# A third chunk with two scans in the edge loop, and one scan left behind it

## What was changed

`TWO_SCANS` gets the chunk 30, which so holds the scans 28 and 29; chunk 31 then gets scan 30. That scan needs the columns that `place` writes in slot 2 of chunk 31, so for a chunk that scans the one right ahead of it `scan_slots()` spreads the pieces over the slots 3 to 11. Behind the loop only scan 31 is left; the store of scan 30, whose slot would be the one after the last, is issued by ACT right behind the last `evacuate`.

```diff
-TWO_SCANS = (12, 20)
+TWO_SCANS = (12, 20, 30)
+PLACED_AT = 3
+LEFT = 1
...
         mine = [(s, p) for s in scans_of(c) for p in PIECES]
+        late = PLACED_AT if scans_of(c) == [c - 1] else 0
         for k, piece in enumerate(mine):
-            at[piece] = (c - ALL_DMA) * NB + k * NB // len(mine)
+            at[piece] = (c - ALL_DMA) * NB + late + k * (NB - late) // len(mine)
...
             evacuate(SLOTS - 1)
-            for s in range(CHUNKS - 2, CHUNKS):
+            store(CHUNKS - LEFT - 1, (CHUNKS - LEFT - 1) % 2)
+            for s in range(CHUNKS - LEFT, CHUNKS):
                 starts(s, s % 2)
                 weigh(s, s % 2)
                 keep_max(s, s % 2)
...
-            for s in range(CHUNKS - 2, CHUNKS):
+            for s in range(CHUNKS - LEFT, CHUNKS):
                 for p in PIECES:
                     scan_piece(s, s % 2, s % RING, p)
```

## What the kernel has to compute

```python
e = leaky_relu(a_src[src] + a_dst[dst], negative_slope=0.2)
e_max = segment_max(e, dst, num_segments=M)
ee = exp(e - e_max[dst])
denom = segment_sum(ee, dst, num_segments=M)
alpha = ee / (denom[dst] + 1e-16)
agg = segment_sum(h[src] * alpha[:, :, None], dst, num_segments=M)
...
hh = gelu(x @ W1[ei] + b1[ei], approximate=False)
out = out + g[..., None] * (hh @ W2[ei] + b2[ei])
```

## Where the time went without the edit

| | us |
|---|---|
| runs (3) | 3586.31 to 3594.53, median 3591.81 |
| the profiled execution | 3591.55 |
| its span in the trace | 3589.6 |
| edge loop, first to last matmul of L1616 | 1640.9 to 3310.9 |
| behind the loop to the end of scan 31 | 3310.9 to 3345.4 |
| first reading of the last stage on POOL | 3363.4 |

### Profiler output for the unedited kernel

How to read it: one execution, slowest core, us unless ns; L and a number is a source line. 1 busy time by engine, 2 the same in 40 slices (tenths; PEclk the granted TensorE clock), 3 DMA queues, 4 the chain that set the end, 5 groups by cost and what they waited for, 6 DMA issues and landing times. The chain is left out here.

```text
span 3589.6 us, 45496 instructions
## 1 busy us (share of the span) xinstructions
PE 3061.1 (85%) x14516; PEld 2406.8 (67%) x14516; DVE 2569.3 (72%) x5236; ACT 1992.2 (55%) x5712; POOL 2437.2 (68%) x2116
## 2 busy tenths in 40 slices
PE   5999999998748899867999999999999999998000
PEld 4777777776646677655777777777777777777000
DVE  6999998886736665534567777877778777777477
ACT  4778778775334555534555555555555555554034
POOL 4657657654287858857777777777777777776473
PEclk9999999999669999988999999999999999999555
DMA  3000000011121211112122322323232232331433
GB/s 107 18 15 30 30 15 30 29 30 36 70 70 41 51 45 34 28 25 77 46 66 84 89 61 78 94 63 87 86 84 71 77 85 60 89 86 38 156 111 80
DMA packets 157938, 221.86 MB, mean 62 GB/s; under 512 B 92195, under 2 KB 124386, under 8 KB 149666
## 3 DMA queue, kind: packets, MB, share of 16 engines
q10 hardware_dynamic: 23184, 121.65, 9.5%
q1 hardware_dynamic: 81042, 78.22, 7.0%
q0 software_dynamic: 53504, 19.60, 4.6%
HBM read 128.27 MB, written 72.63 MB: 56 GB/s over the span
## 5 line engine op out<-in xcount | busy, mean ns | idle before, releaser
L1554 POOL DMA_INDIRECT gathered<-scratch_node_src,gather_index x1280 | 1253.7, 979 | 405.5 <-issue 389.8
L1616 PE MATMUL rows_ps<-table_plane,window_hot 128*128 128x512 f32 x6144 | 1485.4, 400 | 29.5 <-ACT quarter_rows L1721 22.2
L1616 PEld LDWEIGHTS rows_ps<-table_plane,window_hot 128*128 128x128 f32 x6144 | 1152.1, 189 | 357.8 <-issue 62.4
L449 PE MATMUL conv_out<-conv_in,w_conv 128*128 128x512 f32 x3600 | 872.3, 405 | 64.5 <-DVE conv_in L209 39.2
L449 PEld LDWEIGHTS conv_out<-conv_in,w_conv 128*128 128x128 f32 x3600 | 684.5, 190 | 251.4 <-issue 66.8
L1668 ACT ACTIVATE near_squared<-source_rows,window_rows 128x256 f32<-128x256 f32 x768 | 348.6, 502 | 458.2 <-PE rows_ps L1616 457.8
L1802 DVE TENSOR_SCALAR window_hot<-source_rows,window_rows 128x256 fp32r<-128x256 f32 x768 | 250.9, 368 | 300.9 <-PE rows_ps L1616 299.5
L1817 DVE COPY_PREDICATED rows_ps<-window_bits,rows_ps 128x512 f32<-128x512 int32 (+1 forms) x768 | 427.4, 557 | 17.9 <-PE rows_ps L1616 4.7
L278 DVE TENSOR_TENSOR keys<-keys 128x1024 f32<-128x1024 f32 x232 | 350.0, 1549 | 39.4 <-DMA keys<-keys 36.5
L623 POOL TENSOR_TENSOR stat<-stat,minus_half 128x8 f32<-128x8 f32 x64 | 132.0, 2062 | 333.4 <-ACT stat L542 333.4
L1671 ACT ACTIVATE window_hot<-near_squared,one_column 128x512 fp32r<-128x512 f32 x384 | 277.6, 723 | 12.5
(11 more groups left out here) (342 smaller groups left out, 4292.2 us busy)
## 6 DMA issues: line engine op xcount, KB each, us to landing
source_rows<-scratch_src_rows ACTq DMA_DIRECT2D x32, 1536.0 KB, 7.7
scratch_edge_state<-state ACTq DMA_DIRECT2D x32, 768.0 KB
gathered<-scratch_node_src,gather_index POOLq DMA_INDIRECT x1280
scratch_expert_out<-expert_out ACTq DMA_DIRECT2D x16, 1024.0 KB, 3.9
ring<-gathered SPq DMA_DIRECT2D x32, 400.0 KB
x_raw<-in_x_dram ACTq DMA_DIRECT2D x16, 768.0 KB, 4.0
scratch_res<-normed ACTq DMA_DIRECT2D x16, 512.0 KB, 2.6
res_group<-scratch_res SPq DMA_DIRECT2D x16, 512.0 KB
```

What stands on the lines that cost most here:

```text
L449: m = nc.tensor.matmul(out[:, bank, :].rearrange("p (b j) -> p b j", j=J), wt(a), src[par][:, b, :, dd, kh:kh + J], start=(i == 0 and q == ...
L1554: pool.indirect_dma_start(stage[par][:, f, :], None, d["node_src"], off(ap=idx[par][:, f:f + 1], axis=0))\
L1616: m = mm(gps[b % 2][:, t, :], pick_hot[b % 2][:, k, 128 * t:128 * t + 128], planes[plane][:, k, :, :].rearrange("p h c -> p (h c)"), start ...
```

## A guess before measuring

PE's matmuls were taken to bound the loop's ordinary chunks, and a chain of DVE scans the stretch behind it. -16.3 (tail) + 7.9 (chunk 30) + 0.6 (chunk 31) = -7.8 us, from 3591.55 to 3583.8; range 3579.5 to 3588.5.

## Measured

The edit hardly moved the run time (-0.24%).

| | before | after |
|---|---|---|
| median of 15 runs, us | 3589.43 | 3581.69 |
| lowest to highest | 3586.31 to 3594.53 | 3579.81 to 3586.89 |
| profiled execution, span | 3589.6 | 3580.1 |
| chunk 30 | 51.63 | 58.45 |
| last pick of the loop to end of the last scan | 34.5 | 18.2 |

The ratio of after to before is 0.9976, with a 95% interval of 0.9969 to 0.9983: 8.6 us (0.24%) faster, between 6.1 and 11.1. The medians differ by 7.7. The changed kernel has one more run on another chip (e11): 3581.51 against 3592.05, ratio 0.9974 (0.9965 to 0.9983).

A forecast was written before the change was run, and what follows sets the result against it.

The forecast's parts named there:

- Part 1: Behind the loop: scan 30 and most of the wait ahead of scan 31 go, saving 16.3 us (15.5 to 17.0).
- Part 2: Chunk 30, now with scans 28 and 29: two PE gaps, each with a clock drop, cost 7.9 us (6.4 to 9.5).
- Gap 1: PE's first idle time in chunk 30, around slot 2: 3.47 us in chunk 12, corrected for expert steps to 2.8.
- Gap 2: PE's second idle time in chunk 30, around slot 8: 2.90 us in chunk 12, corrected to 2.1.
- the correction for the table load: Chunk 30 has no Gelu between its scans, so its second Exp needs no table load: 0.8 us off Gap 2.
- can't save more: The limit on Gap 2's saving of 0.8 us: with more, the second Exp would begin ahead of its data.
- so I take a drop: Behind Gap 2 of 2.1 us the clock was taken to drop, costing 1.5 us, with a third of doubt.
- the first rival of the prediction: The clock keeps its pace behind Gap 2: 1.5 us less, 3582.3 us, chance 0.24.
- the clock rule: In the edge loop, PE's clock drops after long gaps, costing 1.5 us; a gap of 1.26 us brought none.
- Part 3: Chunk 31, with scan 30 in slots 3 to 11: a PE gap of 1.2 us, net +0.6 us (0 to 1.5).
- The slower rivals: DVE and POOL obstruct each other (3601 us), or the clock stays low to the loop's end (3606); together chance 0.04.
- The rule on the table load's drain: A skill page counts a drain of about 1.38 us on top of the load: Gap 2 0.7, no drop, 3580.9 us.

The follow-up runs named there:

- e11: The changed kernel unchanged, run once more on another chip: 3581.51 us, ratio 0.9974.
- e1: Kernel before, with ACT issuing starts(30) and starts(31) together behind the loop, ahead of both weigh, keep_max and store; no scan moved: 3585.41 against 3590.14 us, ratio 0.9987.
- e7: Changed kernel with scan pieces laid out by hand in chunks 12, 20, 30 and 31, and starts(31) ahead of the last evacuate: 3577.15 us, ratio 0.9961.
- e10: Changed kernel with chunks 30 and 31 laid out by hand, starts(31) ahead of the last evacuate, and an unused 128x1 tile ahead of window_hot: 3576.11 us, ratio 0.9954.
- e6: Changed kernel with a Gelu between the two scans of chunk 30, written to a free column of an old tile: 3584.01 us, ratio 0.9975.
- e2: Changed kernel with a Gelu between the two scans of chunk 30, written to a new 128x1 tile ahead of window_hot: 3573.06 us, ratio 0.9957.
- e5: Changed kernel with only an unused 128x1 tile added ahead of window_hot, no instruction on it: 3576.91 us, ratio 0.9959.
- e4: Changed kernel with chunk 31's nine pieces laid out by hand, none in slot 8, where place() is: 3577.43 us, one run.
- e3: Changed kernel with chunk 30's 18 pieces laid out by hand, none in place()'s slots, pieces 4 and 5 in different slots: 3575.78 us, ratio 0.9957.
- e8: e7 with an unused 128x1 tile ahead of window_hot: 3575.75 us, ratio 0.9954.

## Review

### Why the prediction was right, and where it was not

The direction and the size held, the size in part by luck: 3583.8 was forecast, 3581.69 measured; 7.8 us of gain were forecast, and the medians give 7.7, the ratio 8.6, the two traces 9.5. The 2.1 us between the forecast and the measured time are the 2.1 us by which the execution that the forecast starts from, 3591.55, lay over the later median of 15 runs, 3589.43. By its steps:

- Part 1, the tail: -16.3 forecast, -16.2 measured, with 0.67 of wait forecast and 0.63 measured. e1 shows that the 3.88 us were ACT's order. The ring copy was no wait in the changed kernel, as said; e7 and e10 show how near it is.
- Part 2, chunk 30: +7.9 forecast, +6.8 measured. Gap 1 2.8 forecast, 2.84 measured. Gap 2 2.1 forecast, 1.80 measured: the correction for the table load was right in kind (e6 gives it back), and its size was 1.0 instead of 0.8. The Exp began 0.03 us behind its data (3252.66, the data at 3252.63), so it could not begin earlier, as said; but the "can't save more" was read from chunk 12, where Exp came 0.8 us behind its data, and in chunk 30 with its Gelu (e6) it came 1.0 behind (3257.18, the data at 3256.19). The sum counts only idle time: the slots that end in the two gaps, 3221.50 to 3228.32 and 3252.13 to 3257.93, took 3.0 and 2.0 us more than a slot of 3.8, which with the one drop gives 6.6 of the 6.8. The step that failed is "so I take a drop": the clock stayed at 1.00 behind gap 2, in both profiles of this kernel. That is the first rival of the prediction, 1.5 us less, at the chance of 0.24.
- Part 2, the clock rule itself: I read the drop off the length of the gap. e2 and e5 had gaps of 2.86 and 2.77 without one and a gap of 1.90 with one. A length between 1.5 and 2.9 us doesn't fix it. The other row that the drop rested on, the attention stretch of the earlier trace rows, doesn't either. The same instructions with the same gap of 2.12 us, in the changed kernel and in e1 (PE's busy time, then the clock):

```profile
1082.73:1088.73 6.00, 3.88 (x23) 0.75 0.20 60
```

```profile
1082.84:1088.84 6.00, 3.88 (x36) 1.00 0.19 60
```

So a gap of one length goes either way from one execution to the next, and the choice for gap 2 could not be made from its length; what decides stays open. The price of a drop, 1.5 us, held in chunk 30 each time. Behind the second gap of chunk 12 it was 2.3 us in the kernel before (48 matmuls in 13.82 instead of 11.5; the 2.5 of the prediction runs to the end of DVE's stretch) and 1.5 in e4, with the same instructions up to there.
- Part 3, chunk 31: +0.6 forecast, with a gap of 1.2; the gap was 1.38 (e4 takes it away), and the loop's end came 0.3 us later relative to the chunk's start. On PE it is 1.38 against the 0.16 and 0.44 of before, 0.8 more; DVE begins the stretch of chunk 31 a little late in the changed kernel, so some of this is counted in chunk 30. No drop there.
- The slower rivals: neither came. 46 gathers of POOL beside the two scans took 44.60 us, 0.97 each, as in chunk 12.
- The sum by the traces is -9.4, the forecast was -7.8. With gap 2 free of a drop it would have been -9.3; the differences that are left, up to 0.3 us each, nearly cancel.
- The rule on the table load's drain (the Trainium skill, "ScalarE: Activation LUTs", section "What ACT_TABLE_LOAD costs") would have made the missing load worth 2.2 us and the time 3580.9. That time is nearer to the measured one than the forecast is, but not by its mechanism: gap 2 was 1.80 us and not 0.7, e6 measured 1.0 for the load, and in the changed kernel an Exp starts 0.01 us behind the end of its load (3221.68 + 1.28, 3222.97). The rows decide.

### What to carry to other kernels

Work moved into a loop that another engine bounds costs what it does to the single slot, not its share of the chunk: here 11 us of DVE work fitted into a chunk of 52 us at a cost of half a microsecond, once the slots with place() held no piece of a scan and the wait for Exp stood in a later slot than its data (e3). Price a moved piece from a place in the trace where the same thing already happens, and then correct for what differs there (here an expert step and a table load). And before a loop is made faster, look for the engine that is just behind it: the layout of chunk 30 gained 6 us (e3), the layouts of 12 and 20 took 17 us out of the loop and gained nothing (e7), since POOL's gathers wait for nothing of the loop.

### What the runs showed of the hardware

- A tile of 4 bytes per partition ahead of `window_hot` and what follows it made the same program some 5 us faster (e5; ratio 0.9959 against 0.9976, with intervals that overlap a little): 6144 matmuls at a median of 393 instead of 397 ns, chunks of 51.89 instead of 52.10 us. The medians are so in all four kernels that had the tile (e2, e5, e8, e10) and in none of the nine profiles without it. Which of the moved tiles does it was not tried.
- PE's clock fell from 2.4 to 1.2 GHz behind idle times of 1.9 to 3.6 us in the edge loop and came back while PE worked on; 1.5 us were lost, or 2.3 behind the second gap of chunk 12 in the kernel before. Gaps of 1.8, 2.77 and 2.86 us in chunk 30 passed without it. Two profiles of the changed kernel had the same drops in chunk 30, but an attention stretch with one gap of 2.12 us had a clock of 0.75 in one execution and of 1.00 in another.
- A Gelu between two Exp costs 1.0 us on the path here (gap 2 of 2.82 us in e6 against 1.80; 2.77 in e2 against 1.90 in e5), of the 1.28 us of the table load that it makes necessary ahead of the second Exp.
- POOL's 1280 gathers went on at 0.94 us each, the longer ones up to 1.7, with 0.30 us between them, and the last began between 3307.5 and 3315.3 in 13 executions, whether the loop ended at 3302 (e8) or at 3323 (e6).
